# A fused state-space mixer and ternary FFN on one core: another order of work, queues and engines in the preparation ahead of the scan

**Profile.** How to read it: one execution, slowest core, us unless ns; L and a number is a source line. 1 busy time by engine, 2 the same in 40 slices (tenths; PEclk the granted TensorE clock), 3 DMA queues, 4 the chain that set the end, 5 groups by cost and what they waited for, 6 DMA issues and landing times.

```text
span 646.2 us, 10107 instructions
## 1 busy us (share of the span) xinstructions
PE 548.3 (85%) x3616; PEld 403.1 (62%) x3616; DVE 552.3 (85%) x806; ACT 510.7 (79%) x752; POOL 464.5 (72%) x175
## 2 busy tenths in 40 slices
PE   5666587579999999999899889998779988988974
PEld 2232246479999999989899779973334433433421
DVE  3978596699999999999999999987888888798760
ACT  1549597799999999989999789968775775675751
POOL 1966066099999899999999989965365465455551
PEclk9959759699999999999999989999998999999988
DMA  8873036011211463127331283434253244243242
GB/s 296 338 321 135 34 138 226 30 50 52 66 53 63 97 166 100 51 64 173 95 94 60 80 221 123 123 107 66 41 99 73 58 97 75 57 91 81 61 95 65
DMA packets 67732, 69.67 MB, mean 108 GB/s; under 512 B 47234, under 2 KB 47234, under 8 KB 65508
## 3 DMA queue, kind: packets, MB, share of 16 engines
q1 hardware_dynamic: 65572, 64.84, 33.7%
q0 software_dynamic: 2112, 4.19, 3.9%
HBM read 50.02 MB, written 8.52 MB: 91 GB/s over the span
## 4 chain that ended last, share of the span: by engine, by line
POOL 25%; ACT 20%; issue 19%; PE 15%; DVE 13%; DMA 5%; SPq 3%; POOLq 0%; DVEq 0%; ACTq 0%
POOL arena L424 12%; POOL arena L458 10%; ACT arena L608 8%; ACT arena L604 6%; PE ps L1062 3%; PE ps L1046 3%; POOL arena L468 3%; DVE arena L781 3%; DMA arena<-c_rows 2%; DMA arena<-w_all 2%; DVE arena L734 2%; SPq L242 2%; DVE arena L731 2%; PE ps L934 2%; DVE arena L869 2%
## 5 line engine op out<-in xcount | busy, mean ns | idle before, releaser
L424 POOL TENSOR_TENSOR arena<-arena 128x2048 f32<-128x2048 f32 x63 | 286.6, 4604 | 27.6 <-DVE arena L781 25.0
L781 DVE TENSOR_TENSOR_SCAN arena<-arena,ps 128x512 f32<-128x512 f32 x256 | 287.2, 1195 | 7.3 <-PE ps L1049 4.3
L608 ACT ACTIVATE arena<-arena,a_neg 128x512 f32<-128x512 f32 x256 | 165.0, 709 | 9.1 <-DVE arena L781 9.0
L1062 PE MATMUL ps<-ident,arena 128*128 128x128 f32 x1024 | 155.0, 274 | 6.8 <-POOL arena L424 3.5
L1062 PEld LDWEIGHTS ps<-ident,arena 128*128 128x128 f32 x1024 | 120.0, 141 | 10.9 <-POOL arena L424 6.7
L1095 PE MATMUL ps<-arena 128*128 128x512 bf16 x512 | 114.0, 379 | 3.9 <-DVE arena L869 3.4
L604 ACT ACTIVATE arena<-arena,bT 128x512 f32<-128x512 f32 x160 | 101.9, 708 | 6.0 <-DVE a_neg L771 4.6
L1046 PE MATMUL ps<-arena 128*128 128x128 f32 x768 | 103.6, 279 | 3.5 <-DVE arena L781 3.4
L1049 PE MATMUL ps<-ident,arena 128*128 128x128 f32 x640 | 97.6, 277 | 8.8 <-ACT arena L604 6.4
L1046 PEld LDWEIGHTS ps<-arena 128*128 128x128 f32 x768 | 94.8, 195 | 5.2 <-ACT arena L604 3.4
L458 POOL TENSOR_TENSOR arena<-arena 128x1024 f32<-128x1024 f32 x32 | 77.4, 2418 | 25.4 <-DVE arena L869 25.4
(11 more groups left out here) (91 smaller groups left out, 595.9 us busy)
## 6 DMA issues: line engine op xcount, KB each, us to landing
arena<-w_all SPq DMA_DIRECT2D x16, 1024.0 KB, 7.7
arena<-c_rows SPq DMA_DIRECT2D x64, 256.0 KB, 3.2
arena<-x SPq DMA_DIRECT2D x4, 1024.0 KB, 10.7
w_ternary<-arena SPq DMA_DIRECT2D x8, 512.0 KB, 3.1
arena<-w_ternary SPq DMA_DIRECT2D x8, 512.0 KB, 5.0
arena<-x POOLq DMA_DIRECT2D x4, 1024.0 KB, 9.5
out<-arena SPq DMA_DIRECT2D x16, 256.0 KB, 2.3
arena<-ctx_t SPq DMA_DIRECT2D x2, 1024.0 KB, 8.6
```

The costliest lines, as they stand in the source:

```text
L424: nc.gpsimd.tensor_tensor(hs[:, k % RING, :, :], hs[:, k % RING, :, :], c_bc[:, s:s + 1, :].to_broadcast([P, KE, L]), ALU.mult).then_inc(S ...
L608: nc.scalar.activation(dA[:, s, i, :], delta_u[:, b, 0, i, :], ACT.Exp, scale=a_neg[:, i, n:n + 1]).then_inc(S["dA_ready"], 1)
L781: nc.vector.tensor_tensor_scan(out=hs[:, k % RING, i, :], data0=dA[:, k % 2, i, :], data1=ps[:, 4 + i, :], initial=0.0, op0=ALU.mult, op1= ...
L1062: last = mm(ps[:, c, i * P:(i + 1) * P], hs[:, k % RING, i, c * P:(c + 1) * P], ident[:], start=(n == 0 and i == 0), stop=(n == DS - 1), i ...
```

**Old kernel.**

| what | value |
|---|---|
| median of 3 runs | 650.7 us |
| the profiled execution's own time, its span | 648.16 us, 646.2 us |
| mean granted TensorE clock | 0.947 |
| preparation, scan, FFN (cut at 120 and 420 us) | 120, 300, 226 us |
| DVE, ACT, POOL, PE busy in the first 120 us | 87.68, 74.10, 60.77, 77.76 us |
| the same in 120:420 us | 291.85, 289.23, 284.29, 282.59 us |
| granted clock in the three stages | 0.82, 0.98, 0.97 |

**Computes.**

```python
def reference(x, ctx, ...):                       # x: 4 x 512 x 512, ctx: 4 x 512 x 256
    # mixer, layer norm of x as the gate z
    xp = in_proj_w @ ctx                           # 512 channels, 512 steps
    u = silu(conv4(xp) + conv_b)
    dt_lo, Bm, Cm = split(x_proj_w @ u)            # 16, 16, 16 rows
    delta = softplus(dt_proj_w @ dt_lo + dt_proj_b)
    A = -exp(A_log)
    state = state * exp(delta * A) + (delta * u) * Bm      # scan over the 512 steps, 16 states
    y = (sum_n state * Cm + D * u) * silu(layernorm(x))
    x = x + y
    # FFN with ternary weights and 8 bit activations
    qw(w) = clip(round(w / m), -1, 1) * m,  m = mean(abs(w))    # w_gate, w_up, w_down
    qa(a) = clip(round(a * 127 / max|a|), -128, 127) / (127 / max|a|)
    h = silu(qa(xn) @ qw(w_gate)) * (qa(xn) @ qw(w_up)),  xn = layernorm(x)
    return x + qa(rms_norm(h)) @ qw(w_down)
```

**Change tried.** It touches the preparation only, and two waits behind it. The small loads of the projections move from the queue of SyncE (SP) to POOL's; the context comes in four pieces, and weight pieces are loaded between the other loads; the third weight's last two pieces are asked for earlier in SP's order. The three pairs of PSUM banks are given out in rotation in the order of `UNIT_USERS`, which is also PE's order, and each user waits for the reader of the one three before it. PE's sum over partitions is one product of four columns, which DVE then adds. Five of the eight pieces are cut by one Sign instruction of ACT each, the other three by DVE as before. The copies of the turned delta u move from ACT to DVE. The orders of ACT, DVE and POOL change, and the wait for `skip` moves to its first use. The new order of PE itself is left out of the diff below; the rest is cut to its core.

```diff
+        wsum = sb("wsum", [P, 3])
...
+        DVE_CUT, ACT_CUT = ((0, 1), (0, 2), (1, 0)), ((0, 0), (0, 3), (1, 1), (1, 2), (1, 3))
...
-        UNIT = (0, 2, 4)
-        CONV_UNIT = ((0, 1), (2, 0), (1, 2), (0, 1))
-        DT_UNIT = (((2, 0), (1, 2)), ((0, 1), (2, 0)))
-        Z_UNIT = ((1, 2), (2, 0), (0, 1), (1, 2))
-        DU_UNIT = ((0, 1), (1, 2), (2, 0), (0, 1))
-        def two(unit):
-            return ps[:, UNIT[unit]:UNIT[unit] + 2, :]
+        UNIT_USERS = (("conv", 0, 0), ("conv", 0, 1), ("conv", 1, 0), ("conv", 1, 1), ("conv", 2, 0), ("conv", 2, 1),
+                      ("conv", 3, 0), ("conv", 3, 1), ("dt", 0, 0), ("dt", 1, 0), ("dt", 0, 1), ("dt", 1, 1),
+                      ("dt", 2, 0), ("dt", 3, 0), ("dt", 2, 1), ("dt", 3, 1), ("z", 0, 0), ("z", 0, 1), ("z", 1, 0),
+                      ("du", 0, 0), ("z", 1, 1), ("du", 0, 1), ("z", 2, 0), ("z", 2, 1), ("du", 1, 0), ("du", 1, 1),
+                      ("z", 3, 0), ("z", 3, 1), ("du", 2, 0), ("du", 2, 1), ("du", 3, 0), ("du", 3, 1))
+        def two(kind, b, h):
+            at = UNIT_USERS.index((kind, b, h)) % 3 * 2
+            return ps[:, at:at + 2, :]
+        def unit_read(kind, b, h):
+            n = b * 2 + h + 1
+            return {"conv": ("conv_steps", n * 6), "dt": ("delta_ready", delta_count(b, h)), "z": ("szT_ready", n),
+                    "du": ("duT_ready", n)}[kind]
...
-            load(in_s, in_t.rearrange("(k p) n -> p k n", p=P), "ctx_loaded")
             ctx_v = ctx_t.rearrange("(k p) n -> p k n", p=P)
-            load(ctx[:, :, 0:2 * L], ctx_v[:, :, 0:2 * L], "ctx_loaded")
+            x_v = x.rearrange("b (k p) n -> p b k n", p=P)
+            def load_x(b):
+                sp.dma_start(gate_rows(b), x_v[:, b, :, :]).then_inc(x_loaded[b], 16)
+            def load_ctx(b):
+                sp.dma_start(ctx[:, :, b * L:b * L + L], ctx_v[:, :, b * L:b * L + L]).then_inc(ctx_loaded[b], 16)
+            load_ctx(0)
+            load(in_s, in_t.rearrange("(k p) n -> p k n", p=P), "in_loaded")
             load(cw[:], conv_w.rearrange("(k p) n -> p k n", p=P), "conv_loaded")
             with nc.allow_non_contiguous_dma("one column for each channel"):
                 load(cb[:], conv_b.rearrange("(k p) -> p k", p=P), "conv_loaded")
-            x_v = x.rearrange("b (k p) n -> p b k n", p=P)
-            def load_x(b):
-                sp.dma_start(gate_rows(b), x_v[:, b, :, :]).then_inc(x_loaded[b], 16)
             load_x(0)
-            load(ctx[:, :, 2 * L:], ctx_v[:, :, 2 * L:], "ctx_late_loaded")
-            load_x(1)
-            with nc.allow_non_contiguous_dma("one column for each channel"):
-                load(dsk[:], d_skip.rearrange("(k p) -> p k", p=P), "consts_loaded")
-            load(a_neg[:], a_log.rearrange("(k p) n -> p k n", p=P), "consts_loaded")
-            sp.wait_ge(S["started"], 1)
...
             def load_weight(w, k):
                 sp.dma_start(w_full(W_AT[w][k]), w_all[w * 4 + k, :, :]).then_inc(w_loaded[w][k], 16)
             def store_weight(w, k):
-                sp.wait_ge(S["w_staged"], w * 4 + k + 1)
+                if (w, k) in ACT_CUT:
+                    sp.wait_ge(S["w_staged_act"], ACT_CUT.index((w, k)) + 1)
+                else:
+                    sp.wait_ge(S["w_staged"], DVE_CUT.index((w, k)) + 1)
...
+            load_weight(0, 0)
+            load_ctx(1)
+            load_weight(0, 1)
+            load_weight(0, 2)
+            load_ctx(2)
+            load_weight(0, 3)
+            load_x(1)
+            load_ctx(3)
+            load_weight(1, 0)
+            load_weight(1, 1)
             load_x(2)
-            for k in range(4):
-                load_weight(0, k)
+            load_weight(1, 2)
+            load_weight(1, 3)
             load_x(3)
-            for k in range(4):
-                load_weight(1, k)
+            load(a_neg[:], a_log.rearrange("(k p) n -> p k n", p=P), "consts_loaded")
+            with nc.allow_non_contiguous_dma("one column for each channel"):
+                load(dsk[:], d_skip.rearrange("(k p) -> p k", p=P), "consts_loaded")
+            store_weight(0, 0)
+            store_weight(0, 1)
             sp.wait_ge(S["in_proj_done"], NB * 2)
             load_weight(2, 0)
             load_weight(2, 1)
+            store_weight(0, 2)
             store_c(0)
-            store_weight(0, 0)
-            store_weight(0, 1)
             store_c(1)
-            store_weight(0, 2)
             store_weight(0, 3)
-            for k in range(4):
-                store_weight(1, k)
+            sp.wait_ge(S["w_summed"], 4)
+            load_weight(2, 2)
+            store_weight(1, 0)
+            sp.wait_ge(S["w_summed"], 5)
+            load_weight(2, 3)
+            store_weight(1, 1)
+            store_weight(1, 2)
+            store_weight(1, 3)
             sp.wait_ge(S["c_stored"], 16 * NB)
             def load_c(k):
             load_c(0)
             load_c(1)
-            sp.wait_ge(S["w_summed"], 4)
-            load_weight(2, 2)
-            sp.wait_ge(S["w_summed"], 5)
-            load_weight(2, 3)
...
+            def load(dst, src, s):
+                nc.gpsimd.dma_start(dst, src).then_inc(S[s], 16)
+            xp_v = xp_t.rearrange("(k p) n -> p k n", p=P)
+            pool.wait_ge(S["started"], 1)
+            load(xp_s[:, :, 0:DR], xp_v[:, :, 0:DR], "proj_loaded")
+            load(xp_s[:, :, B_AT:XD], xp_v[:, :, DR:DR + 2 * DS], "proj_loaded")
+            for at in (0, XD):
+                load(dt_s[at:at + DR, :], dt_t, "proj_loaded")
+                load(dt_s[at + DR:at + DR + 1, :], dt_b.rearrange("(a n) -> a n", a=1), "proj_loaded")
...
+            for b in range(3):
+                x_power(b)
+                x_norm(b)
+            du(0)
+            du(1)
+            x_power(3)
+            x_norm(3)
+            du(2)
+            du(3)
+            pool.wait_ge(S["consts_loaded"], 16 * 2)
+            for k in range(KE):
+                nc.gpsimd.tensor_scalar(skip[:, k, :], ident[:], dsk[:, k:k + 1], None,
+                                        ALU.mult).then_inc(S["skip_ready"], 1)
...
+            def cut_weight(w, k):
+                act.wait_ge(S["w_scaled"], w * 4 + k + 1)
+                nc.scalar.activation(w_cut(W_AT[w][k]), halves(w_full(W_AT[w][k])), ACT.Sign,
+                                     bias=minus_magic[:]).then_inc(S["w_staged_act"], 1)
...
-            def keep_duT(b):
-                act.wait_ge(wq_stored[1][b], 16)
-                for h in range(2):
-                    act.wait_ge(S["duT_psum"], b * 2 + h + 1)
-                    nc.scalar.activation(turned[:, b, 2 * h:2 * h + 2, :], two(DU_UNIT[b][h]),
-                                         ACT.Copy).then_inc(S["duT_ready"], 1)
             act.preload_act_table_set("silu_and_others")
             last_tap(0, 0)
+            sum_weight(0, 0)
             last_tap(0, 1)
+            sum_weight(0, 1)
             last_tap(1, 0)
-            sum_weight(0, 0)
+            sum_weight(0, 2)
             last_tap(1, 1)
-            sum_weight(0, 1)
-            sum_weight(0, 2)
+            sum_weight(0, 3)
             last_tap(2, 0)
             silu_u(0)
-            sum_weight(0, 3)
+            act.wait_ge(S["dve_consts"], 2)
+            scale_weight(0, 0)
+            silu_u(1)
             last_tap(2, 1)
-            silu_u(1)
             last_tap(3, 0)
-            act.wait_ge(S["dve_consts"], 1)
-            scale_weight(0, 0)
+            cut_weight(0, 0)
             scale_weight(0, 1)
+            sum_weight(1, 2)
+            scale_weight(0, 2)
+            last_tap(3, 1)
             act.wait_ge(S["consts_set"], 3)
             keep_xdbl(0)
-            last_tap(3, 1)
-            scale_weight(0, 2)
-            keep_bT(0)
             silu_u(2)
             scale_weight(0, 3)
-            sum_weight(1, 0)
             silu_u(3)
+            cut_weight(0, 3)
             act.preload_act_table_set("softplus")
             softplus(0, 0)
             softplus(1, 0)
+            keep_xdbl(1)
             softplus(0, 1)
             softplus(1, 1)
-            keep_xdbl(1)
-            keep_bT(1)
-            scale_weight(1, 0)
-            scale_weight(1, 1)
+            keep_bT(0)
             softplus(2, 0)
             softplus(3, 0)
+            softplus(2, 1)
+            scale_weight(1, 0)
+            softplus(3, 1)
+            keep_bT(1)
+            act.preload_act_table_set("silu_and_others")
+            silu_z(0, 0)
+            silu_z(0, 1)
+            scale_weight(1, 1)
             scale_weight(1, 2)
-            softplus(2, 1)
-            softplus(3, 1)
+            silu_z(1, 0)
+            cut_weight(1, 1)
+            silu_z(1, 1)
+            cut_weight(1, 2)
+            silu_z(2, 0)
+            silu_z(2, 1)
             scale_weight(1, 3)
-            act.preload_act_table_set("silu_and_others")
-            silu_z(0)
-            keep_duT(0)
-            silu_z(1)
```

(183 more changed lines are left out.)

17 lines of the change are left out of this document (3 added, 14 removed).

**Outcome.** Faster: a run takes 3.6% less time than it did.

The changed kernel takes 626.41 us, the median of 4 runs (625.08 to 628.53), beside 650.42 us for the kernel before on the same chip: ratio 0.9637, 95% interval 0.9607 to 0.9666, so 24.0 us or 3.6% faster. The profiled execution has a span of 623.3 us and a mean granted clock of 0.960.

The account below looks back on a forecast made before the run. ACT's work (near 88 us without waits) and POOL's tail (101 to 105 us) bound the preparation, ending near 103 us, 17 us earlier; 650.7 - 17 = 633.7 us. Expected 633.5 us, between 627.5 and 641.0 us.

Parts of the forecast that it names:

- which was to end near 103 us: End of the preparation: POOL's and ACT's bounds together, with some waits, put it near 103 us, 17 us earlier.
- the chain of cuts, sums and late pieces: Preparation before: eight cuts on DVE, the third weight's sums with two late pieces, mean, then `a_neg` at 119.95 us.
- POOL waited 21.43 us for the first stores of cut weights: Preparation before: POOL was said to wait 21.43 us for these stores although delta was there.
- ACT's busy time becomes 76.3 us and DVE's falls below 80 us: Preparation: ACT gives away 7.8 us of copies, takes 10.0 us of Signs; DVE takes copies, loses five cuts with stalls.
- the delta of batch 0 would be ready near 68 to 72 us: Preparation: when POOL's tail could begin, put near 68 to 72 us.
- four products take 20.3 us: POOL's tail in the preparation: its four products of delta and u were priced at 20.3 us.
- the normalization: POOL's tail: one batch's normalization, priced at 8.3 us, a quarter of 33.0 us, with 1 us for its power.
- its last turning, copies and `a_neg`: End of POOL's tail in the preparation: the last turning, copy and `a_neg` were to add about 3 us.
- POOL's tail: Second bound of the preparation: delta of batch 0, products, normalization and last steps, giving 101 to 105 us.
- the scan and the FFN keep their lengths: Behind the preparation: no change in length, so the 17 us come straight off 650.7 us.
- the strongest way to a slower end: Preparation: DVE's copies and cuts stall beside POOL's products, giving 122 us and a 653 us kernel; slower had chance 0.03.
- a floor (here 88 us: ACT's bound in the preparation: with an earlier first tap ACT would be through near 88 us if it never waited.

**Why the forecast had the direction and missed the size.**

The kernel went from 650.4 to 626.4 us, 24.0 us, where 17 us and 633.5 us were forecast, with 627.5 us as the lower end: the gain was put too small by 7 us. Of these, 3.4 us lie in the preparation, which was to end near 103 us and ended at 99.6 us, 2.5 us behind it, and 1.2 us are the difference between profiled and median runs and the forecast's base of 650.7 us. The preparation's 99.6 us with all else as forecast would give 630.3 us, within the range; the 2.5 us and the 1.2 us took the result out of it at the lower end. In the profiled executions, 20.4 of the 24.0 us lie in the preparation (the last small step ahead of the scan, `a_neg`, moved from 119.95 to 99.58 us), 2.5 us behind it, and the rest is the difference between profiled and median runs.

**Main cause.** The length of the preparation was set by waits and by DVE instructions held beside POOL's, and the change removes some of both in two places that add. The runs below were made beside a kernel before of 649.1 us, where the changed kernel stands at 625.5 us by its ratio. With the first half of the preparation (loads and orders up to the last convolution step) put back, the kernel took 637.7 us, 12.2 us more than changed; with the second half put back (all cuts on DVE, the copies of delta u on ACT, late loads of the third weight), 635.7 us, 10.2 us more. As ratios to the kernel before, the two halves give 2.0% and 1.6% of the 3.6%.

- First half: before, DVE waited 4.09 us for the first mean and 2.57 us for a tap within the convolution, and one more batch's statistics, 3 us, stood in it, which now come behind it; its last step ended at 62.2 us, now at 52.2 us, with no wait. The engines' new order needs the new order of loads: with the old loads alone put back the kernel took 635.8 us, since ACT then waits 10.21 us for the first weight piece between two taps, and the convolution ends 10.0 us later. What the new loads give under the old orders was not tried.
- Second half: before, all eight cuts stood on DVE behind the second mean, and three of their instructions met POOL's products and took 4.9 to 5.6 us each, 12.8 us more than the 1.22, 0.69 and 0.69 us of their like; the third weight's sums came behind them, and its last pieces were loaded so late that DVE waited 5.06 us more. Sign on ACT takes the cuts of five pieces from DVE, for 10.0 us of ACT's time. With all cuts back on DVE, at early places, the kernel took 641.7 us, 16.2 us more than changed, 11.3 us of them in the preparation; when POOL's products were shortened there to 8 of 512 columns (so that most of the product is left out; beside a kernel before of 649.4 us), 628.8 us, the slow cuts were back at 0.69 and 1.22 us, and the preparation was 8.3 us shorter, just what the last two held cut instructions had cost. The other 3 us of preparation are DVE's work on five more pieces. So the holding of cuts by products is shown, not only seen side by side. The run with the whole second half put back is not the kernel before in every detail: there POOL's last normalization and its four `skip` matrices stood beside the cuts and took 11.56 and 8.54 us instead of 8.24 and 2.35 us, and its late products ended the preparation, which held cuts and the late third weight had ended in the kernel before. So the half's 10.2 us are measured, and their split into held cuts and late loads is not. Beside the cut of 5.55 us at 81.32 us, the timeline of DVE before shows two more held cuts:

```profile
86.90 4.89 DVE L734 TENSOR_SCALAR arena<-arena 128x2048 bf16<-128x2048 bf16 x1
...
98.55 4.92 DVE L734 TENSOR_SCALAR arena<-arena 128x2048 bf16<-128x2048 bf16 x1
```

The Trainium skill, "SBUF — State Buffer", section "Who interferes with whom", says that a DVE `tensor_scalar` in a two-port mode and a GpSimd operation hold a shared pair of SBUF ports for the whole instruction, one blocking the other; by that rule the traces agree, 4.88 us against 0.69 us. For PSUM the Trainium skill, "VectorE: DVE Perf Modes", section "Why PSUM operands drop a tier", says that an operand in PSUM keeps a DVE instruction out of the two-port mode; the copies out of PSUM, at 1.22 us beside a running product, agree.

**The forecast step by step.**

- That the chain of cuts, sums and late pieces ended the preparation before: right, though it names one held cut of 5.55 us where the trace has three (5.55, 4.89 and 4.92 us). That POOL waited 21.43 us for the first stores of cut weights though delta was there: wrong. The softplus that completes the delta of batch 0 ended at 78.4 us, so the store held POOL only for the last 2.5 us, to 80.96 us. POOL's first product now starts at 64.42 us, because delta comes 14.1 us earlier; stores moved forward alone could not have brought it under 78.4 us.
- That ACT's busy time becomes 76.3 us and DVE's falls below 80 us: measured 76.07 and 74.70 us, right; ACT's first tap came at 12.08 us, where about 11 us were expected.
- That the delta of batch 0 would be ready near 68 to 72 us: this is the step that failed in the preparation. It was ready at 64.3 us, and POOL started at 64.4 us. The forecast gave no row for this term, and with delta at 78.4 us before it granted 6 to 10 us where the trace shows 14.1 us: 10.0 us from the earlier end of the convolution, which the sum nowhere names, and 4.1 us behind it, where ACT now takes the last silu at once (at 52.22 us, for a convolution that ends at 52.2 us), while before it first scaled and summed weights and came to it 4.5 us late.
- That four products take 20.3 us: mis-sized. That price was taken from products that had met cuts; the four of the changed kernel met none and take 8.98 + 4.56 + 4.55 = 18.1 us. Against that, the normalization took 9.2 us where 8.3 were given, the tail had 2.0 us of waits for PE between the products, and its last turning, copies and `a_neg` took 4.7 us where 3 were given. With the measured terms, 64.4 + 18.1 + 1.0 + 9.2 + 2.0 + 4.7 = 99.4 us instead of 101 to 105 us. The errors partly cancelled: delta, at the middle of its range, and the products were together about 8 us too long, the other terms 4.6 us too short.
- The forecast named POOL's tail as the last bound. The chain of waits after runs at the end over ACT's last scaling and Sign and the store of that piece, which frees the bytes for DVE's copy; POOL's tail arrives 0.5 us later, with PE's last turning done at 97.8 us, so the two bounds are nearly equal:

```profile
89.90 1.99 ACT arena L537
91.89 0.02 issue
91.91 2.01 ACT arena L543
93.93 0.02 issue
93.94 3.34 DMA w_ternary<-arena
97.29 0.02 issue
97.31 0.57 DVE arena L789
```

- That the scan and the FFN keep their lengths: in the profiled executions they took 523.7 us against 526.2 us, 2.5 us less. This step missed as well. Whether that is an effect of the change stays open: four executions of the changed kernel alone differ by 3.5 us (625.08 to 628.53 us), and the same remainder is 523.7 us with the first half put back, 525.5 us with the second, 526.8 us with the copies on ACT and 529.5 us with all cuts on DVE, though the code behind the preparation hardly differs between them. In the execution with 529.5 us the granted clock was 0.97 in 100 us late in the FFN where the changed kernel had 1.00; but another execution of that same kernel took 642.55 us at a mean clock of 0.952, the profiled one 642.08 us at 0.940, so the mean clock does not order them.
- That the strongest way to a slower end is cuts and copies stalling beside POOL's products, with 653 us: it did not come. The mechanism is there for cuts, and it is worth 8.3 us of preparation in the kernel with all cuts on DVE. The change keeps only three pieces on DVE, and just one of their six instructions was longer, 0.98 us beside a normalization on POOL; the copies were never held. With the copies back on ACT the kernel took 630.4 us, so moving them to DVE gained 4.9 us.

**What to carry to other kernels.**

Where no engine is near its limit in a stage, walk the waits of the engine that feeds the others from the first one on; sums of busy time give a floor (here 88 us, where the preparation took 99.6 us) and miss by the waits that are left. When an engine waits for two things, look up when each of them came: POOL's wait of 21.43 us was put down to a store, but all except 2.5 us of it would have stood without that store. Move an order of work and the order of its loads together: with the old loads put back the changed kernel lost 10 us. Put DVE's scalings and clips from SBUF to SBUF where GpSimd has no long operation, or give them to ScalarE, even if that costs as much busy time: here five Signs took 10.0 us in place of 9.6 us of cuts, and the preparation was 11.3 us shorter.

**What the hardware showed that was not expected.**

- A tiny DVE instruction is held as well: adding a constant to 128 x 4 numbers took 1.94 us in the changed kernel, when it met POOL's second product, and 0.17 us when it met none. The timeline of DVE shows both:

```profile
33.28 0.17 DVE L783 TENSOR_SCALAR var_x<-mv_x 128x4 f32<-128x4 f32 x1
...
71.50 1.94 DVE L783 TENSOR_SCALAR var_x<-mv_x 128x4 f32<-128x4 f32 x1
```

- Holding goes both ways: two products took 10.25 us together where a cut met them and 8.98 us in the changed kernel. With the second half of the preparation put back, four operations of 128 x 128 numbers on POOL took 8.54 us while DVE cut piece after piece, and 2.35 us where it did not. Two reductions of 128 x 2048 numbers, which met POOL's third product in the changed kernel, took 4.47 us together, as elsewhere.
